# Graph network on one core: TensorE forms its gather addresses a quad at a time, and the PSUM banks are dealt out anew

## What was changed

The three bf16 parts of the node table become three tensors of their own. The block numbers of all 25 tiles are loaded at the start of a group, in place of 12 and then 13. Before a quad's waits, `lower_ap` is called on its twelve window addresses, and before a scatter's waits on the 25 column addresses of the counting products. Gathered rows get two PSUM banks in place of three, turned destination one-hots two in place of one; the low one-hots have a semaphore of their own and are all turned before the destination ones. The counting products go behind the sixth tile of the scatter in place of its end.

```diff
-        big = sb("big", [P, 12100])
+        big = sb("big", [P, 9600])
+        part_n = [sb(f"part_n{k}", [P, D, NBS], bf16) for k in range(3)]
...
-        ps_rows, ps_dst, ps_lo, ps_sum_r, ps_shift, ps_src = bank[0:3], bank[3], bank[4], bank[5], bank[6], bank[7]
+        ps_rows, ps_dst, ps_lo, ps_sum_r, ps_shift, ps_src = bank[0:2], bank[2:4], bank[4], bank[5], bank[6], bank[7]
...
-                        V.tensor_tensor(picked[q % 3][:, 0:m], ps_rows[q % 3][:, 0:m * SPAN * D].rearrange(
+                        V.tensor_tensor(picked[q % 3][:, 0:m], ps_rows[q % 2][:, 0:m * SPAN * D].rearrange(
...
                             if phase == 0:
-                                ch.do(A.copy(lo_hot[:, a:c, :].rearrange("p j e -> p (j e)"), ps_lo[:, 0:(c - a) * P]))
-                            A.copy(dst_hot[:, a:c, :].rearrange("p j e -> p (j e)"), ps_dst[:, 0:(c - a) * P]).then_inc(s["trc"], 1)
+                                A.copy(lo_hot[:, a:c, :].rearrange("p j e -> p (j e)"), ps_lo[:, 0:(c - a) * P]).then_inc(s["ltrc"], 1)
+                            A.copy(dst_hot[:, a:c, :].rearrange("p j e -> p (j e)"), ps_dst[q % 2][:, 0:(c - a) * P]).then_inc(s["trc"], 1)
...
-                def gather(g, b, h, u):
-                    regs = []
-                    if u == 0:
-                        wait(s["hotT"], g + 2)
-                        wait(s["blk"][b], 16 * h + 16)
-                    first = HTILES[u][0]
-                    regs = first_blocks(b, *HTILES[u])
+                def gather(g, b, h, u, regs):
                     for q in HALVES[u]:
                         a, c = QUADS[q]
 
-                        wait(s["rowsfree"], NQ * g + (q + 5 if q > 2 else (7, 5, 6)[q]))
+                        window = [[t[:, :, bass.ds(regs[j], SPAN)] for t in part_n] for j in range(a, c)]
+                        for j in range(c - a):
+                            for k in range(3):
+                                pe.lower_ap(window[j][k])
+                        if q == 0:
+                            wait(s["hotT"], g + 2)
+
+                        wait(s["rowsfree"], NQ * g + (q + 6 if q > 1 else (7, 6)[q]))
                         for j in range(a, c):
                             for k in range(3):
-                                last = mm(ps_rows[q % 3][:, (j - a) * SPAN * D:(j - a + 1) * SPAN * D].rearrange("p (d s) -> p d s", d=D),
-                                          lo_T[b][:, j * P:(j + 1) * P], parts_n[:, k, :, bass.ds(regs[j - first], SPAN)],
-                                          start=k == 0, stop=k == 2)
+                                last = mm(ps_rows[q % 2][:, (j - a) * SPAN * D:(j - a + 1) * SPAN * D].rearrange("p (d s) -> p d s", d=D),
+                                          lo_T[b][:, j * P:(j + 1) * P], window[j - a][k], start=k == 0, stop=k == 2)
                         last.then_inc(s["rows"], 1)
-
-                        wait(s["trc"], NQ * g + (q + 1))
-                        for j in range(a, c):
-                            if phase == 0:
+                        if phase == 0:
+
+                            wait(s["ltrc"], NQ * g + (q + 1))
+                            for j in range(a, c):
                                 mm(ps_lo[:, (j - a) * P:(j - a + 1) * P], lo_T[b][:, j * P:(j + 1) * P], ident_b[:, :],
                                    start=True, stop=True)
-                            last = mm(ps_dst[:, (j - a) * P:(j - a + 1) * P], dst_T[b][:, j * P:(j + 1) * P], ident_b[:, :],
+
+                        wait(s["trc"], NQ * g + (q + 1 if q else 2))
+                        for j in range(a, c):
+                            last = mm(ps_dst[q % 2][:, (j - a) * P:(j - a + 1) * P], dst_T[b][:, j * P:(j + 1) * P], ident_b[:, :],
                                       start=True, stop=True)
                         last.then_inc(s["tr"], 1)
-                    return regs
 
                 def scatter(g, b, u, regs=()):
                     a, c = HTILES[u]
+
+                    columns = [ps_src[:, bass.ds(r, SPAN)] for r in regs]
+                    for o in columns:
+                        pe.lower_ap(o)
                     wait(s["typx"], 2 * g + (u + 1))
-                    wait(s["trc"], NQ * g + (HALVES[u][-1] + 2))
+                    wait(s["trc"], NQ * g + (HALVES[u][-1] + 3))
...
                     for j in range(a, c):
+                        if regs and j == 6:
+                            wait(s["ltrc"], NQ * g + (NQ + 1))
+                            for i in range(TG):
+                                mm(columns[i], lo_hot[:, i, :], blk7_b[b][:, i, :], start=False, stop=True, skip_group_check=True)
                         last = mm(ps_sum_r[:, 0:cols], dst_hot[:, j, :], typ_x[:, j, 0:cols], start=j == 0, stop=j == TG - 1)
-                    if regs:
-                        wait(s["trc"], NQ * g + (NQ + 1))
-                        for j in range(TG):
-                            last = mm(ps_src[:, bass.ds(regs[j], SPAN)], lo_hot[:, j, :], blk7_b[b][:, j, :],
-                                      start=False, stop=True, skip_group_check=True)
                     last.then_inc(s["agg"], 1)
...
                 def group(g, b, h, first=False):
-                    regs = gather(g, b, h, 0)
+                    wait(s["blk"][b], 16 * h + 16)
+                    regs = first_blocks(b, 0, TG)
+                    gather(g, b, h, 0, regs)
                     if not first:
                         scatter(g - 1, 1 - b, 1)
-                    regs += gather(g, b, h, 1)
+                    gather(g, b, h, 1, regs)
```

More of the change, by code:

```diff
@@ L247, in build @@
         dst_T = [carve(SLOTS, dt=bf16) for _ in range(2)]
-        parts_n = carve(3, D, NBS, dt=bf16)
         carve = carver(work)
@@ L292, in build @@
             "p (j s d) -> p j s d", s=2, d=D) for k in range(2))
-        scaled_rows = [carve(TG, 2, D) for _ in range(2)]
+        scaled_rows = [t[:, :, :].rearrange("p d b -> p (d b)")[:, 0:TG * 4 * D].bitcast(f32).rearrange(
+            "p (j s d) -> p j s d", s=2, d=D) for t in part_n[0:2]]
         w_four = node_buf[:, 26 * HID:28 * HID]
@@ L345, in build @@
         gen = [sems(f"gen{k}", "idx hot acc hhot hist", "xfree gat") for k in range(2)]
-        rl = [sems(f"rel{k}", "row hotT rows rowsfree tr trc typx agg accc shm sh shd", "blk") for k in range(2)]
+        rl = [sems(f"rel{k}", "row hotT rows rowsfree tr trc ltrc typx agg accc shm sh shd", "blk") for k in range(2)]
         gs = sems("sheafg", "idx hot acc tr xt hp hs vd vfree rr rused same msg sp ms idxo", "xfree gat scat")
@@ L675, in _ @@
             for s in rl:
-                for n in ("hotT", "trc", "accc", "sh", "shd"):
+                for n in ("hotT", "ltrc", "accc", "sh", "shd"):
                     dve.sem_inc(s[n], 1)
+                dve.sem_inc(s["trc"], 2)
                 dve.sem_inc(s["rowsfree"], NQ)
@@ L829, in edge_fields @@
                 ch.do(V.memset(bank[7][:, 0:NBS], 0.0))
-                ch.do(V.memset(parts_n[:, :, :, NB:NBS], 0.0))
+                for k in range(3):
+                    ch.do(V.memset(part_n[k][:, :, NB:NBS], 0.0))
                 ch.wait()
@@ L835, in table_of @@
             def table_of(v):
-                in_parts(v, [parts_n[:, k, :, 0:NB].rearrange("p d b -> p b d") for k in range(3)], rest_n)
+                in_parts(v, [t[:, :, 0:NB].rearrange("p d b -> p b d") for t in part_n], rest_n)
                 ch.wait()
```

## The program it belongs to

```python
def rgcn_conv(x, src, dst, edge_type, W, root, bias):
    x_src = x[src]                                   # 400,000 gathered rows of 16
    msg = jnp.zeros((src.shape[0], W.shape[2]), x.dtype)
    for r in range(NUM_RELATIONS):                   # 8 relations
        msg = msg + jnp.where((edge_type == r)[:, None], x_src @ W[r], jnp.zeros((), x.dtype))
    cnt = jnp.zeros((num_nodes, NUM_RELATIONS), x.dtype).at[dst, edge_type].add(1.0)
    norm = 1.0 / jnp.maximum(cnt[dst, edge_type], 1.0)
    agg = jax.ops.segment_sum(msg * norm[:, None], dst, num_segments=num_nodes)
    return agg + x @ root + bias
```

## Where the time went without the edit

| what | value |
|---|---|
| median of 3 runs | 11304.62 us (11300.15 to 11330.28) |
| the profiled execution's own time | 11310.51 us, span 11308.6 us |
| granted TensorE clock, whole span | 0.81 |
| TensorE matmul busy | 9209.2 us (81%) |
| VectorE / ScalarE / GpSimd busy | 7654.7 / 4258.6 / 3947.2 us |
| 700 to 3640 us (relational stage, phase 0), TensorE / VectorE / ScalarE busy | 2493.48 / 1758.59 / 862.55 of 2940 us, clock 0.88 |
| 3760 to 5900 us (phase 1), the same | 2055.70 / 1526.67 / 437.94 of 2140 us, clock 0.94 |
| 6200 to 11200 us (sheaf layer), the same | 4012.69 / 3504.11 / 2773.93 of 5000 us, clock 0.71 |

### One profiled run, no edit

The page is one execution under the profiler, slowest core; times in us unless marked ns, Lnnn a source line. Parts: engine busy times, 40 slices in busy tenths (PEclk is TensorE's granted clock), DMA queues, the critical chain, the costliest instruction groups (busy, mean ns, idle before and its releaser), DMA issues.

```text
span 11308.6 us, 276063 instructions
## 1 busy us (share of the span) xinstructions
PE 9209.2 (81%) x87990; PEld 7896.1 (70%) x87990; DVE 7654.7 (68%) x13703; ACT 4258.6 (38%) x9438; POOL 3947.2 (35%) x3353
## 2 busy tenths in 40 slices
PE   0588888888888999999996778888888888788876
PEld 0577777777777777777775666776767766676665
DVE  9655555555556777777775576776777777677766
ACT  0122233222232222222221555555555555555554
POOL 0000000000000000000000777777777777777774
PEclk9888888888888999999996677777776677777776
DMA  1111111111111222222222111111111111111110
GB/s 35 58 70 70 70 70 69 65 69 70 70 70 59 81 81 83 85 81 82 86 81 45 18 17 17 17 17 17 17 17 17 17 17 17 17 17 17 17 17 12
DMA packets 271532, 522.13 MB, mean 46 GB/s; under 512 B 153460, under 2 KB 204660, under 8 KB 271092
## 3 DMA queue, kind: packets, MB, share of 16 engines
q1 hardware_dynamic: 169076, 442.54, 11.3%
q0 software_dynamic: 102400, 78.85, 4.6%
HBM read 508.57 MB, written 12.56 MB: 46 GB/s over the span
## 4 chain that ended last, share of the span: by engine, by line
PE 47%; POOL 27%; issue 14%; ACT 5%; DVE 4%; DMA 1%; POOLq 0%; DVEq 0%; ACTq 0%; SPq 0%
PE bank L1439 17%; PE bank L1462 15%; POOL work L483 14%; POOL xx_both L483 13%; PE bank L1449 5%; PE bank L1447 3%; ACT work L1266 2%; PE bank L1476 2%; PE bank L1466 1%; PE bank L1678 1%; DVE work L642 1%; DVE work L643 1%; ACT big L1312 1%; PE bank L1655 1%; ACT work L1337 1%
## 5 line engine op out<-in xcount | busy, mean ns | idle before, releaser
L1439 PE MATMUL bank<-big 128*128 x19200 | 2363.9, 238 | 305.0 <-issue 297.9
L1439 PEld LDWEIGHTS bank<-big 128*128 128x128 bf16 x19200 | 1782.9, 101 | 821.4 <-issue 421.9
L483 POOL DMA_INDIRECT xx_both<-x_table,idx x1600 | 1958.9, 1224 | 519.4 <-issue 460.4
L483 POOL DMA_INDIRECT work<-x_table,idx x1600 | 1931.1, 1207 | 518.5 <-issue 463.5
L879 DVE TENSOR_TENSOR node_buf<-bank,node_buf 128x448 f32<-128x448 f32 (+1 forms) x1792 | 1027.3, 573 | 1385.4 <-PE bank L1439 1334.1
L1462 PE MATMUL bank<-work 128*128 128x136 f32 (+1 forms) x12800 | 1720.2, 296 | 8.6 <-issue 0.4
L1678 PE MATMUL bank<-big 128*128 128x112 f32 x6400 | 1355.8, 387 | 428.9 <-DVE agg L1173 381.1
L1462 PEld LDWEIGHTS bank<-work 128*128 128x128 f32 x12800 | 1648.6, 207 | 36.4 <-issue 25.3
L1678 PEld LDWEIGHTS bank<-big 128*128 128x128 f32 x6400 | 1233.8, 291 | 554.6 <-issue 548.1
L1266 ACT COPY work<-bank 128x512 f32<-128x512 f32 (+1 forms) x1792 | 973.2, 543 | 1651.5 <-PE bank L1449 1651.5
L1265 ACT CAST xx_both<-bank 128x512 bf16<-128x512 f32 (+1 forms) x896 | 484.2, 540 | 1866.1 <-PE bank L1449 1866.1
(11 more groups left out here) (221 smaller groups left out, 12448.7 us busy)
## 6 DMA issues: line engine op xcount, KB each, us to landing
big<-lo_table SPq DMA_DIRECT2D x256, 800.0 KB, 4.4
big<-dst_table SPq DMA_DIRECT2D x256, 800.0 KB, 5.9
xx_both<-x_table,idx POOLq DMA_INDIRECT x1600
work<-x_table,idx POOLq DMA_INDIRECT x1600
node_buf<-win_table SPq DMA_DIRECT2D x128, 36.0 KB
blk_row<-block_table SPq DMA_DIRECT2D x256, 0.1 KB
sums<-agg SPq DMA_DIRECT2D x5, 792.0 KB
win_table<-big SPq DMA_DIRECT2D x1, 3528.0 KB, 31.5
```

Source lines behind the costliest of these rows:

```text
L483: return pool.indirect_dma_start(out=to, out_offset=None, in_=table, in_offset=bass.IndirectOffsetOnAxis(ap=at, axis=0))
L1439: last = mm(ps_rows[q % 3][:, (j - a) * SPAN * D:(j - a + 1) * SPAN * D].rearrange("p (d s) -> p d s", d=D), lo_T[b][:, j * P:(j + 1) * P] ...
```

## Expected

TensorE was taken to set the pace in both relational stages, much of it sequencer time. Savings of 346 + 230 = 576 us, taken as 545 for the clock, brought 11305 to 10760 us, range 10480 to 11060.

## Timing with the edit

Faster: a run takes 9.0% less time than it did.

The changed kernel took 10295.2 us (10290.45 to 10310.74, 4 runs) against 11317.45 us for the kernel before on the same chips: a ratio of 0.910, 95% interval 0.907 to 0.912. That is 1022 us less, where 545 were forecast; the time lies under the forecast's range of 10480 to 11060 us.

A forecast was written before the change was run, and what follows sets the result against it.

The forecast's parts named there:

- That the products pay for addresses one at a time, and that these can be worked out ahead: Gather products, both relational stages: one 46 ns register operation each; working addresses out before a quad's waits overlaps TensorE's queue.
- a quad saves at most 1.61 - 1.14 = 0.47 us: Gather quads: twelve products take 1.61 us after a drained queue, 1.14 queued under a scatter; full saving 2.9 us a group.
- 1.8 were forecast: Second relational stage: 128 groups of 19.4 us save 1.8 us each, 230 us in all.
- VectorE's 13.8 us of work a group: Second relational stage: VectorE's work and its order begin to show, with the saving put at 1.8 us a group.
- 2.7 were: First relational stage: 128 groups of 23.6 us save 2.7 us each, 346 us in all.
- Sixty to eighty per cent of it: Share of the 2.9 us a group counted, since twelve 46 ns operations still take 0.55 us: 2.1 us a group.
- one wait of 1.15 us shortened by 0.6: First stage, before the last tile: second destination bank and reordered turns shorten the 1.15 us wait by about 0.6 us.
- The single load cancels out: Group start: second load (0.86 to 1.10 us each) moves there, but six tiles of scatter hide it; about no net change.
- A denser TensorE is granted a lower clock: Whole kernel: a busier TensorE may get a lower clock, so the saving is taken as 545 us, not 576.
- Two row banks in place of three cost little: Gathered rows' PSUM banks: giving up the third should cost little, as VectorE has slack; no size given.

## Review

### Why the prediction had the direction right and the size wrong

The main cause of the measured gain: TensorE's gather products were paced by register operations, one in front of each product. With the addresses of a quad (four tiles, twelve gather products) worked out ahead, its products start some 60 ns apart in place of 124, and the three tensors let the twelve addresses stand in three operations. Taking only the addresses ahead out of the changed kernel, those of the gather windows and of the counting products, brought it from 10295 back to 11104 us, 809 of the 1022 us. In the second convolution (phase 1), which has no counting products, the group went from 15.15 back to 19.2 us; how the loss in the first one (phase 0) is split between the two kinds of address was not measured.

- **That the products pay for addresses one at a time, and that these can be worked out ahead: right.** The profile before had it in 124 ns a product beside one operation of 46 ns each. After, they run ahead of their quad: the next quad's three operations start from 4412.18 to 4412.44 us, while the last of the twelve products before them still start (until 4412.45). Before, the operation stands ahead of the product's weight load (starts at 2010.04 and 2010.14 us) and not, as the forecast read it, between the load and the product; the sum does not change by that.
- **The step that failed: a quad saves at most 1.61 - 1.14 = 0.47 us.** The 1.14 us of a quad issued under a scatter were taken for what the array needs. Its twelve products in the profile before:

```profile
L1439 PE MATMUL bank<-big x8: 219/223/227, 4991.2 to 4991.6; 128*128 x8
L1439 PE MATMUL bank<-big x4: 227/231/232, 4991.7 to 4992.1; 128*128 x4
```

Eight start 0.06 us apart, because their operations had begun to run under the scatter (the first at 4990.57 us, 0.59 us before its product), and the last four follow 0.11 to 0.12 us apart, paced by the sequencer again. With all operations ahead twelve products start over 0.70 us, so the ceiling was 0.91 us a quad, about double. In phase 1 a quad with its turned one-hots went from about 2.0 to 0.92 us, and the group from 19.7 to 15.15 us, 4.6 us where 1.8 were forecast. The forecast took off part of that gain for VectorE's 13.8 us of work a group, but these still fitted into 15.15. Phase 0 gained 3.4 us where 2.7 were.
- **Sixty to eighty per cent of it, for twelve operations of 46 ns stay: wrong in the number, and it hid a second effect.** Twelve addresses lie in three operations (six if the parts share a tensor, and the changed kernel with one tensor took 10586 us, 290 more). Each holds the sequencer about 0.13 us though the profile gives it 74 ns, so a sum of durations is too low. With the addresses ahead alone, six operations of 74 ns in a row start over 0.7 us, so time lies outside the reported durations; where it goes was not shown. Place and number were not varied fully apart: at the products there were 75 operations a group in every kernel, ahead of them 38 or 19.
- **The banks: one wait of 1.15 us shortened by 0.6.** That wait fell to 0.66 us, by nearly as much as forecast, but this was the small part: 0.6 us in 128 groups are 77 us. With the banks of before put back into the changed kernel it took 10660 us, so they carry 365 us. The prediction looked at the waits of the old pace; at the new pace ScalarE's copies of 0.58 us become the next limit. With the addresses ahead as the only change to the kernel before, phase 0 gained nothing (23.8 us a group in both), because each quad's turned one-hots stood behind two copies: 1.95 us from quad to quad, as the slow products had taken. In phase 1, with two banks for the turned destination one-hots a quad took 0.92 us, with one 1.23.
- **The single load cancels out: wrong.** It costs: with two loads again the changed kernel took 10067 us, 228 us less. The load of 1.87 us (2020.79 to 2022.66 us) is longer than what the six tiles of scatter behind the counting products hide, which end at 2022.30 us: in phase 0 TensorE idles 1.21 us at the start of a group, 0.53 us with two loads, and in phase 1 1.17 and 0.21 us.
- **A denser TensorE is granted a lower clock: wrong way round.** From 700 to 3400 us the clock before was 0.88, after (700 to 3000 us) 0.97; in phase 1 it went from 0.94 to 0.99. The 31 us that the forecast took off for it (576 to 545) are a term that no run shows. The granted clock in these traces is either 1.00 or 0.50 (before, 1.00 from 2020.70 to 2022.70 us, 0.50 from 2013.95 to 2014.60), so 0.88 is 24% of a group of 23.8 us at 0.50, 5.7 us; 0.97 is 6% of 20.4, 1.2 us. Turned one-hots start 0.107 us apart in that stretch at 0.50 and 0.055 at 1.00. If TensorE were busy throughout and all its work slowed by as much, half of that time would be lost, so by this estimate the clock carries at most 2.2 of the 3.4 us that phase 0 gained, and likewise at most 1.0 of 4.6 in phase 1. Groups that ran wholly at 1.00 say more: in phase 1 the kernel before had 39 of them at 19.26 us on average and the changed one 110 at 15.14, so 4.1 us are gained without the clock. In phase 0 the kernel before had none; the one with only the three tensors, also at 23.8 us a group, had 7 at 22.45, the changed one 80 at 19.91, which is 2.5 us of the 3.4. What made the grant rise was not isolated.
- **Two row banks in place of three cost little:** not measured by itself. In phase 1 after, TensorE waits about 1.6 us a group for a row bank, with VectorE 91% busy. The kernel with the old banks, three of them for rows, had 0.2 us of such waits a quad at most and was slower, so on balance the exchange of banks pays.

The parts do not add. Addresses ahead alone gave 370 us, and everything else alone 222 us; together they gave 1022. Each was held by the other's limit. In phase 1 a quad took 1.83 us with two banks and the addresses at their products, 1.23 us with the addresses ahead and one bank, and 0.92 us with both.

### What to carry to other kernels

If a matmul takes its address from a register, look in the trace for register operations between the matmuls and compare the spacing with that of like matmuls that have fixed addresses: the difference is the ceiling, and it was here 124 ns against 55 to 61 with none in between. Do not take a faster stretch of the same code for the floor, because it can still have some of the operations in it: twelve products took 1.14 us there and 0.86 after the change. Once the sequencer is free, look for the next limit in the handoff of banks (1.23 us a quad with one bank here, 0.92 with two), and keep long register loads under work that is already queued (a load of 1.87 us at the group's start cost 228 us).

### What the runs showed of the hardware

- Register operations between products, by kind: with plain ones of 32 ns and fused ones of 37 ns the median step between products was 113 ns, with fused ones of 46 ns 124 ns. Ahead of the products, one with two addresses and one with four both hold the sequencer about 0.13 us (median step 133 ns in both kernels).
- A pair of a bf16 weight load of 128 columns and a product of 112 columns followed the last pair after 58 ns at a granted clock of 1.00 (the mean of twelve; the median over both stages is 61 ns). Turned one-hots of 128 columns start 55 to 56 ns apart (four in 0.22 us, 4413.44 to 4413.66).
- One load of 12, 13 and 25 numbers into registers took 0.86, 1.10 and 1.87 us, 71 to 85 ns a number.
